# Second cross-attention, plain half: f16 parts of the probabilities turned by DMA in place of f32 transposes on TensorE; eight constant products in the last feed-forward; the folded value weights in another PSUM bank

## Chip, core and metric

One core of a Trainium2 chip runs the whole program. The metric is the device time of one execution in microseconds (us). TensorE's clock has two levels, 1.2 and 2.4 GHz; the profile gives the granted clock as a share of the higher one.

## The reference

Four layers, each a cross-attention to a small context and a feed-forward, run over x of 4 batches x 256 tokens x 256 features. The context has 4 x 64 rows of 64 features. The change lies in the second of the two attentions with "KC" weights (layer L2) and, by one line, in the last feed-forward. L2's attention, cut to what matters:

```python
q_hk = (hidden_q @ Wq.T).reshape(b, s, H, K)
q_big = einsum('bshk,hkq->bshq', q_hk, w_kc_q)
q_r = einsum('bshq,hqr->bhsr', q_big, W_qr)
k_r = einsum('bld,hdr->bhlr', kv_rope, W_kr)
attn = softmax(einsum('bhsr,bhlr->bhsl', q_r, k_r), axis=-1)
ctx_c = einsum('bhsl,bld->bhsd', attn, kv_rope)
ctx_lat = einsum('bhsd,hkd->bshk', ctx_c, w_kc_kv)
x = x + ctx_lat.reshape(b, s, H * K) @ Wo.T
```

There are 16 heads (8 pairs). Nothing in it depends on the position of the query, so for one batch the scores are x times one matrix of 256 x (16 heads x 64 keys), and the output is the probabilities times one matrix of (16 x 64) x 256. The kernel folds the weights with the context into these two matrices first.

## The kernel before

x is held as 8 tiles of 128 tokens by 256 features. Each engine runs its own list of instructions in order and is held back by semaphores alone; the order below is written out by hand. Most large products are made from f16 parts: a number times 64 is split into a high f16 part and a low one (the remainder), and high x high, high x low and low x high are added up.

**The fold** (`pe_fold2` at L871, `act_fold2` at L964, `dve_fold2` at L1003) takes the 8 pairs of heads in turn. For pair q TensorE multiplies the rotary weights (`folded`, L877), the keys of the pair before (`pe_keys2`, L943), the chain into the query weights (`chained`, L887), the values of all batches with the pair's value weights (`values`, L899), the query weights (`queries`, L906), and the next pair's value weights times the output weights (`pe_fold_values`, L695). In pairs 2 to 5 it also transposes two tiles of the normed x (`turned`, L913). ScalarE copies the values out of PSUM as f32 into `fold_f` (L968) and the high parts of the keys (L961); VectorE makes their low parts (L1000) and copies the value weights into `e_pair` (L1015). GpSimd has nothing to do in the fold but one power for the layer norm. Its GpSimd list is x_ready, `pool_ln`, `pool_plain`.

**The plain half** (`pe_plain` at L1240, `act_plain` at L1296, `pool_plain` at L1320, `dve_plain` at L1329) then takes 16 events n = (batch b, half of the heads, one of two tiles q). An event is 128 tokens x 512 (8 heads x 64 keys):

- TensorE: `scores(n)`, six f16 products of 512 columns (L1257 to L1259). The PSUM bank is free when event n-4 has been read.
- VectorE: `softened(n)`, the maximum (L1337) and the subtraction into SBUF (L1340); `summed(n)`, the sum (L1347) and its reciprocal (L1348), after the exponential.
- ScalarE: the exponential (L1303).
- GpSimd: the probabilities times the reciprocal (L1327).
- TensorE: `transposed(n)`, four f32 transposes (L1270); ScalarE copies them to `plain_pt` (L1310).
- TensorE: `output(n)`, four f32 products of 256 columns (L1282), each issued as two instructions.
- VectorE: `added` for each second event, x plus the result (L1353), and the statistics of the new tile (L256).

TensorE's list goes `scores(n)`, `transposed(n-2)`, `output(n-3)` for n = 1, 2, ...; VectorE's goes `softened(n)`, `summed(n)`. SyncE issues all DMAs: the weights of the heads, then those of the next layer (`sp_pre2`, `sp_first_chunk`), then the next feed-forward's. After the last output TensorE begins the next layer with transposes at L300 (`pe_pre2`). `pe_warm(n, bank)` (L304) issues n products of constants whose result nobody reads.

**The feed-forwards** (`pe_ffn` at L1455) take steps of one tile of 128 hidden features by half of the tokens. A step is `up`, twelve f16 products of 512 columns (L1472 to L1474), and `down` of a step LAG = 10 earlier, twelve f16 products of 256 columns (L1519 to L1521). `down` waits for the low parts that VectorE makes at L1682. Before the first `down` of a gated feed-forward TensorE waits for the copied gates:

```python
if st == LAG and f.gated:
    pe.wait_ge(s.gates, n)
if st >= LAG:
    down(st - LAG)
```

Of the kernel before, what the change touches and what calls it, by code (L numbers as in the profile page):

```python
# [18 lines left out]
P = 128  # L19
D = 256  # L20
KT = D // P
# [71 lines left out]
def build(nc, d, out):  # L93
    ctx = ExitStack()
    with ctx:
# [87 lines left out]
        plain_pt = [take(a, [1024])[0] for a in (10240, 13312)]  # L183
# [11 lines left out]
        def bank(n, k=1):  # L195
# [4 lines left out]
        kvs = Sems("kv", "rot ones")  # L200
# [8 lines left out]
        turns_before = {n: 2 * NT * n for n in range(4)}  # L209
        norms_before = {0: 0, 1: B, 2: B + 2 * NT, 3: B + 4 * NT}  # L210
# [3 lines left out]
               2: Sems("att2", "bt_ps bt e_ps e m_ps mh m f_ps f c_ps c dt_ps dt q s")}  # L214
# [173 lines left out]
        def pe_latent(n):  # L388
            pe, s, again, T0 = nc.tensor, lat, n // 3, turns_before[n]
            if n == 0:  # L390
                pe.wait_ge(kvs.ones, 1)
                pe_ones(28, 0)
# [43 lines left out]
            def transposed(m, i):  # L436
                pe.wait_ge(soft.p, T0 + 2 * m + i + 1)
                if m or i:
                    pe.wait_ge(soft.t, T0 + 2 * m + i)
# [4 lines left out]
            def values(b, q):  # L444
                pe.wait_ge(soft.t, T0 + 4 * b + 4)
# [61 lines left out]
        def act_latent(n):  # L507
            act, s, again, T0 = nc.scalar, lat, n // 3, turns_before[n]
# [29 lines left out]
            def evacuated(m, i):  # L538
                act.wait_ge(soft.t_ps, T0 + 2 * m + i + 1)
# [36 lines left out]
        def dve_latent(n):  # L576
            dve, s, again, me, T0 = nc.vector, lat, n // 3, own["dve"], turns_before[n]
# [5 lines left out]
            def softened(m, i):  # L583
# [5 lines left out]
                if m >= 2:  # L589
                    dve.wait_ge(soft.t_ps, T0 + 2 * m + i - 3)  # L590
                    dve.wait_ge(soft.sums, T0 + 2 * m + i - 3)
# [51 lines left out]
        fold_f = at_f.rearrange("p (b j c) -> p b j c", b=B, j=PAIRS)  # L643
        W_KCQ, W_Q, W_KV, W_O, W_KR, W_QR = 0, 256, 512, 576, 832, 896
# [31 lines left out]
        def pool_folded(n):  # L676
# [9 lines left out]
            else:  # L686
                x_ready(pool, 2 * n)
                pool_ln(2 * n)
                pool_plain()
                pool_pow(pre[2].ms, 1, rms_r[:], rms_e[:], pre[2].r, 0)  # L690

        def pe_fold_values(to, j):

            for h in range(2):
                ins = nc.tensor.matmul(PS[L * h:L * (h + 1), to, 0:D], head_w(j, h, W_KV, DC), head_w(j, h, W_O, D), start=True, stop=True)  # L695
            return ins
# [171 lines left out]
        def pe_fold2():  # L868
# [12 lines left out]
            def chained(q):  # L881
                pe.wait_ge(s.bt, q + 1)
                if 3 <= q < 3 + NT // 2:
                    pe.wait_ge(s.q, q - 2)
# [6 lines left out]
            def values(q):  # L891
                pe.wait_ge(s.e, q + 1)
                pe.wait_ge(s.f, 2 * q)
# [15 lines left out]
            def turned(j):  # L909
                for i in (2 * j, 2 * j + 1):  # L910
                    pe.wait_ge(ln.xn, 4 * NT + i + 1)
                    for k in range(KT):
                        ins = pe.transpose(PS[:, 3, (i % 2) * D + k * P:(i % 2) * D + (k + 1) * P], xn[:, i, k * P:(k + 1) * P], ident[:])  # L913
# [3 lines left out]
            x_ready(pe, 4, 5)  # L917
            pe_fold_values(6, 0).then_inc(s.e_ps, 1)
            pe_warm(4, 0)
            for q in range(PAIRS):  # L920
# [9 lines left out]
                if q + 1 < PAIRS:  # L930
                    pe.wait_ge(*heads_loaded(2, q + 1))
                    pe_fold_values(6, (q + 1) % RING).then_inc(s.e_ps, 1)
                if 2 <= q < 2 + NT // 2:
                    turned(q - 2)

# [26 lines left out]

        def act_fold2():
            act, s = nc.scalar, att[2]  # L964

            def values(q, c):
                act.wait_ge(s.f_ps, q + 1)
                act.activation(fold_f[:, c::2, q, :], PS[:, (5, 7)[c], :].rearrange("p (b c) -> p b c", b=2),  # L968
                               ACT.Copy).then_inc(s.f, 1)

            def values_weights(q):
                act.wait_ge(s.e_ps, q + 1)
                act.activation(e_pair, PS[:, 6, 0:D], ACT.Copy).then_inc(s.e, 1)

            values_weights(0)
            for q in range(PAIRS):
# [15 lines left out]
                if 2 <= q < 2 + NT // 2:  # L992
                    act.wait_ge(ln.xT_ps, ln_T_before[4] + 2 * (q - 2) + 2)
                    act.activation(plain_x[:, 0, :, 2 * (q - 2):2 * (q - 2) + 2, :], pair_ps(3), ACT.Copy, scale=SPLIT).then_inc(ln.xT, 1)
# [8 lines left out]
        def dve_fold2():  # L1003
            dve, s = nc.vector, att[2]
            for q in range(1, PAIRS):
# [7 lines left out]
                if ACT_PAIRS <= q + 1 < PAIRS:  # L1013
                    dve.wait_ge(s.e_ps, q + 2)
                    dve.tensor_copy(e_pair, PS[:, 6, 0:D]).then_inc(s.e, 1)  # L1015
                if 2 <= q < 2 + NT // 2:
                    j = q - 2
                    dve.wait_ge(ln.xT, ln_xT_before[4] + j + 1)
                    for k in range(KT):
                        ins = dve.scalar_tensor_tensor(plain_x[:, 1, k, 2 * j:2 * j + 2, :], pair_ps(3)[:, k, :, :], SPLIT,  # L1020
                                                       plain_x[:, 0, k, 2 * j:2 * j + 2, :], ALU.mult, ALU.subtract)
                    ins.then_inc(s.q, 1)

# [218 lines left out]

        def pe_plain():
            pe, s = nc.tensor, att[2]

            def scores(n):
# [1479 lines left out]
```

## Time and profile before

| | us |
|---|---|
| median of 3 runs | 1240.08 (1238.8 to 1242.91) |
| the profiled execution | 1244.71 |
| its span (first to last instruction) | 1242.8 |
| TensorE busy in the span | 1190.5 (96%) |
| VectorE busy | 916.2 (74%) |
| ScalarE busy | 505.1 (41%) |
| GpSimd busy | 393.3 (32%) |

Times inside the profile count from the start of the span. Matmuls overlap, so the duration of one is longer than the distance between two; the distance is the cost. PEld is the loading of weights into TensorE, which runs beside the products. "Idle before" is the time that an engine stood still in front of an instruction, with what released it.

### The profile page before, as it was taken

The numbers are of one execution on the slowest core, as the hardware profiler recorded it, in microseconds if no ns is written. First come the engines' busy times: TensorE is split into PE (matmuls) and PEld (weight loads), VectorE is DVE, ScalarE is ACT, GpSimd is POOL, SyncE is SP. The second block draws the span as 40 slices with busy tenths as digits, with TensorE's granted clock in tenths as the row PEclk, the third lists the DMA queues.
The fourth block names the chain that finished last, engine by engine and source line by source line (L and its number), as shares of the span: only waits on it lengthen the run. The fifth ranks groups of instructions, "written<-read, shape, count | busy, mean of one in ns | idle before, by whom it ended". The sixth has DMA issues, their size and how long they took to land.

```text
span 1242.8 us, 22004 instructions
## 1 busy us (share of the span) xinstructions
PE 1190.5 (96%) x8593; PEld 769.2 (62%) x8593; DVE 916.2 (74%) x1719; ACT 505.1 (41%) x1142; POOL 393.3 (32%) x397
## 2 busy tenths in 40 slices
PE   8899999999999999999999989999999998899998
PEld 4664559999745566555766745554556665455556
DVE  4778967777668777778657798887676587677776
ACT  3514460111223333334453346653334453455553
POOL 1540216565206333334103330001534051533330
PEclk9999999999999999999999999999999999899999
DMA  4040240000146444443230000003432100433441
GB/s 151 2 162 22 88 147 1 1 1 2 56 168 161 120 119 119 119 119 110 90 144 1 17 1 2 2 2 91 152 117 94 56 19 1 151 110 116 116 126 56
DMA packets 41542, 97.18 MB, mean 78 GB/s; under 512 B 5446, under 2 KB 18246, under 8 KB 39392
## 3 DMA queue, kind: packets, MB, share of 16 engines
q1 hardware_dynamic: 41440, 95.79, 24.8%
q8 instruction: 68, 1.11, 0.4%
q14 instruction: 34, 0.28, 0.1%
HBM read 94.35 MB, written 1.42 MB: 77 GB/s over the span
## 4 chain that ended last, share of the span: by engine, by line
PE 75%; DVE 15%; DMA 3%; issue 3%; ACT 2%; POOL 1%; SPq 0%; DVEq 0%; ACTq 0%; POOLq 0%
PE PS L1472 9%; PE PS L1473 9%; PE PS L1474 9%; PE PS L1519 5%; PE PS L1521 5%; PE PS L1520 5%; PE PS L1085 3%; PE PS L1103 2%; PE PS L307 2%; PE PS L1282 2%; PE PS L1071 2%; PE PS L1073 2%; PE PS L1072 2%; DMA w_stage<-in_up 1%; PE PS L2270 1%
## 5 line engine op out<-in xcount | busy, mean ns | idle before, releaser
L1729 POOL TENSOR_TENSOR arena<-arena,m_g 128x512 f32<-128x512 f32 x142 | 196.8, 1406 | 356.4 <-DMA m_g<-gate_rows 346.6
L1472 PE MATMUL PS<-arena 128*128 128x512 f16 x608 | 231.8, 381 | 3.0 <-DVE arena L1667 2.4
L1473 PE MATMUL PS<-arena 128*128 128x512 f16 x608 | 231.9, 381 | 0.0
L1474 PE MATMUL PS<-arena 128*128 128x512 f16 x608 | 231.7, 381 | 0.0
L1519 PE MATMUL PS<-arena 128*128 128x256 f16 x608 | 166.4, 274 | 7.8 <-DVE arena L1682 6.1
L1521 PE MATMUL PS<-arena 128*128 128x256 f16 x608 | 166.3, 274 | 0.0
L1520 PE MATMUL PS<-arena 128*128 128x256 f16 x608 | 166.3, 274 | 0.0
L1622 ACT ACTIVATE arena<-PS 128x512 f32<-128x512 f32 x112 | 66.8, 597 | 229.9 <-PE PS L1474 223.2
L1670 DVE SCALAR_TENSOR_TENSOR arena<-arena,PS 128x512 f32<-128x512 f32 x112 | 76.7, 685 | 80.9 <-ACT arena L1622 80.3
L1682 DVE TENSOR_TENSOR arena<-arena 128x512 f16<-128x512 f32 x142 | 125.2, 887 | 1.5 <-ACT arena L1633 1.0
L1474 PEld LDWEIGHTS PS<-arena 128*128 128x128 f16 x608 | 59.8, 98 | 72.5 <-issue 1.4
L1472 PEld LDWEIGHTS PS<-arena 128*128 128x128 f16 x608 | 59.8, 98 | 64.9 <-DVE arena L1667 3.8
L1473 PEld LDWEIGHTS PS<-arena 128*128 128x128 f16 x608 | 59.8, 98 | 58.4 <-issue 1.4
L1156 POOL TENSOR_TENSOR arena<-arena 128x256 f32<-128x256 f32 x96 | 67.6, 725 | 79.4 <-DVE arena L1186 79.3
L1633 ACT ACTIVATE arena<-arena 128x512 f16<-128x512 f32 x142 | 87.0, 618 | 1.9 <-PE PS L1521 1.7
L1673 DVE TENSOR_TENSOR arena<-arena,PS 128x512 f32<-128x512 f32 x112 | 77.0, 687 | 12.3 <-PE PS L1474 0.9
L1563 DVE SCALAR_TENSOR_TENSOR arena<-w_stage,arena 128x512 f16<-128x512 f32 x80 | 79.4, 994 | 6.0 <-ACT arena L1558 6.0
L1519 PEld LDWEIGHTS PS<-arena 128*128 128x128 f16 x608 | 59.5, 98 | 37.4 <-issue 9.1
L307 PE MATMUL PS<-causal_b,ident_b 128*128 128x512 bf16 x275 | 66.4, 380 | 3.9 <-DVE arena L2364 3.6
L1520 PEld LDWEIGHTS PS<-arena 128*128 128x128 f16 x608 | 59.6, 98 | 16.8
L1521 PEld LDWEIGHTS PS<-arena 128*128 128x128 f16 x608 | 59.7, 98 | 7.1
L2348 ACT ACTIVATE arena<-PS,arena 128x128 f32<-128x128 f32 (+1 forms) x128 | 52.0, 420 | 21.7 <-DVE arena L2117 21.5
(286 smaller groups left out, 2229.7 us busy)
## 6 DMA issues: line engine op xcount, KB each, us to landing
w_stage<-in_up SPq DMA_DIRECT2D x80, 256.0 KB, 2.9
m_g<-gate_rows SPq DMA_DIRECT2D x70, 256.0 KB, 4.2
arena<-in_heads SPq DMA_DIRECT2D x16, 1088.0 KB, 5.5
w_stage<-in_down SPq DMA_DIRECT2D x80, 128.0 KB, 2.1
m_g<-gate_rows SPq DMA_DIRECT2D x17, 512.0 KB, 3.9
m_g<-gate_rows SPq DMA_DIRECT2D x6, 448.0 KB, 3.9
m_g<-gate_rows SPq DMA_DIRECT2D x6, 384.0 KB, 4.0
m_g<-gate_rows SPq DMA_DIRECT2D x6, 320.0 KB, 4.2
```

Of the source, the lines that this page charges most:

```text
L307: nc.tensor.matmul(PS[:, free, :], ident_b[:], mask_lat, start=True, stop=True)
L1472: pe.matmul(to, w_hi, x_hi, start=(k == 0), stop=False)
L1473: pe.matmul(to, w_lo, x_hi, start=False, stop=False)
L1474: ins = pe.matmul(to, w_hi, x_lo, start=False, stop=(k == KT - 1))
L1519: pe.matmul(to, h_hi, w_hi, start=(c == 0 and i % 2 == 0), stop=False)
L1520: pe.matmul(to, h_hi, w_lo, start=False, stop=False)
L1521: ins = pe.matmul(to, h_lo, w_hi, start=False, stop=(last and i % 2 == 1))
L1563: nc.vector.scalar_tensor_tensor(up_w[:, c % 2, 1, :], up_in[:, c % 2, :], SPLIT, up_w[:, c % 2, 0, :], ALU.mult, ALU.subtract).then_inc(s ...
L1633: act.activation(hid_part(n, 0, st), m_b[:, st % PRODUCTS, :], ACT.Copy).then_inc(s.hi, 1)
L1673: dve.tensor_tensor(m_b[:, st % PRODUCTS, :], a, u_ps, ALU.mult).then_inc(s.prod, 1)
L1682: dve.tensor_tensor(hid_part(n, 1, st), m_b[:, st % PRODUCTS, :], hid_part(n, 0, st), ALU.subtract).then_inc(s.lo, 1)
L1729: pool.tensor_tensor(p, p, m_g[:, st // 2 % 2, st % 2, :], ALU.mult).then_inc(s.c, 1)
```

## The change

In the plain half the four f32 transposes of an event on TensorE and ScalarE's copy of them go. GpSimd now first multiplies the reciprocal by 64 (a tile of 128 x 8) and then the probabilities; ScalarE writes their high f16 part into `plain_parts`, GpSimd subtracts it for the low part, and SyncE issues one transposing DMA for both parts (128 x 1024 f16, 256 KB, from SBUF to SBUF). `output(n)` becomes twelve f16 products of 256 columns, and it stands five events behind `scores(n)` in TensorE's list instead of three. At most two of the DMAs are under way, as each waits for the one two before it. VectorE's order becomes `softened(n)`, `summed(n-1)`; its addition to x also undoes the scaling.

For that the folded values are split too: in the fold ScalarE copies each half of the values twice (f16 and f32, 32 copies instead of 16), and GpSimd subtracts (`pool_values_low`, 16 times 128 x 512). The folded value weights move from PSUM bank 6 to a free half of bank 3, the transposed x from bank 3 to bank 6; with it `chained` waits for `e_pair`, which so far only `values` did. The scores of event 0 are issued within pair 6 of the fold, before pair 7. Twelve constant products stand ahead of the first `output`, and eight behind the wait for the gates in the last feed-forward (n = 3).

The semaphore for the constant ones becomes VectorE's own, and the counts of transposes on TensorE are numbered without this stage. The core of the diff:

```diff
+        plain_parts = [take(a, [2, 512], F16)[0] for a in (14336, 14848, 12288, 12800)]
+        plain_pt = [take(a, [2, 4, P], F16)[0] for a in (10240, 10752, 13312, 13824)]
...
+                pool_values_low()
                 pool_plain()
...
             def chained(q):
                 pe.wait_ge(s.bt, q + 1)
-                if 3 <= q < 3 + NT // 2:
-                    pe.wait_ge(s.q, q - 2)
+                pe.wait_ge(s.e, q + 1)
...
             folded(0)
-            x_ready(pe, 4, 5)
-            pe_fold_values(6, 0).then_inc(s.e_ps, 1)
+            pe_fold_values(3, 0, D).then_inc(s.e_ps, 1)
...
+                if q == PAIRS - 2:
+                    pe.wait_ge(s.q, NT // 2)
+                    pe_plain_scores(0)
...
+        def pool_values_low():
+            pool, s = nc.gpsimd, att[2]
+            for q in range(PAIRS):
+                for c in range(2):
+                    pool.wait_ge(s.high, 2 * q + c + 1)
+                    pool.tensor_tensor(plain_f[:, 1, c::2, q, :], fold_copy(2 * q + c), plain_f[:, 0, c::2, q, :],
+                                       ALU.subtract).then_inc(s.f, 1)
...
-                act.activation(fold_f[:, c::2, q, :], PS[:, (5, 7)[c], :].rearrange("p (b c) -> p b c", b=2),
-                               ACT.Copy).then_inc(s.f, 1)
+                if 2 * q + c >= 4:
+                    act.wait_ge(s.f, 2 * q + c - 3)
+                from_ps = PS[:, (5, 7)[c], :].rearrange("p (b c) -> p b c", b=2)
+                act.activation(plain_f[:, 0, c::2, q, :], from_ps, ACT.Copy, scale=SPLIT)
+                act.activation(fold_copy(2 * q + c), from_ps, ACT.Copy, scale=SPLIT).then_inc(s.high, 1)
...
+            dve_plain_softened(0)
...
+        PLAIN_LAG = 5
...
+        def sp_plain():
+            sp, s = nc.sync, att[2]
+            for n in range(4 * B):
+                b, half, q = plain_event(n)
+                sp.wait_ge(s.lo, n + 1)
+                if n >= 2:
+                    sp.wait_ge(*turns_landed(n - 2))
...
+                sp.dma_start_transpose(plain_pt[n % 4].rearrange("p a j c -> p (a j) c"),
+                                       plain_parts[n % 4].rearrange("p a c -> p (a c)")).then_inc(turns_landed(n)[0], 16)
...
-            def transposed(n):
...
-                for j in range(4):
-                    ins = pe.transpose(PS[:, n % 2, j * P:(j + 1) * P], plain_half(q, half)[:, j * P:(j + 1) * P], ident[:])
...
             def output(n):
...
-                for j in range(4 * half, 4 * half + 4):
-                    ins = pe.matmul(PS[:, (5, 7)[q], 0:D], plain_pt[q][:, j * P:(j + 1) * P], fold_f[:, b, j, :],
-                                    start=(j == 0), stop=(j == PAIRS - 1))
...
+                if n == 0:
+                    pe_warm(12, 5)
+                pe.wait_ge(*turns_landed(n))
+                for j in range(4):
...
+                    pe.matmul(to, p_hi, f_hi, start=(half == 0 and j == 0), stop=False)
+                    pe.matmul(to, p_hi, f_lo, start=False, stop=False)
+                    ins = pe.matmul(to, p_lo, f_hi, start=False, stop=(half == 1 and j == 3))
...
-            for n in range(1, 4 * B + 3):
+            for n in range(1, 4 * B + PLAIN_LAG):
                 if n < 4 * B:
-                    scores(n)
-                if 2 <= n < 4 * B + 2:
-                    transposed(n - 2)
-                if n >= 3:
-                    output(n - 3)
+                    pe_plain_scores(n)
+                if n >= PLAIN_LAG:
+                    output(n - PLAIN_LAG)
...
-            def evacuated(n):
...
-                act.activation(plain_pt[q][:, half * 512:(half + 1) * 512], PS[:, n % 2, :], ACT.Copy).then_inc(soft.t, 1)
...
+            def high(n):
...
+                act.wait_ge(norm.pn, PLAIN_NORM_0 + n + 1)
                 if b:
+                    act.wait_ge(*turns_landed(n - 4))
+                act.activation(plain_parts[n % 4][:, 0, :], plain_half(q, half), ACT.Copy).then_inc(s.high, 1)
...
+            def low(n):
...
+                pool.wait_ge(s.high, 2 * PAIRS + n + 1)
+                pool.tensor_tensor(plain_parts[n % 4][:, 1, :], plain_half(q, half), plain_parts[n % 4][:, 0, :],
+                                   ALU.subtract).then_inc(s.lo, 1)
...
+                me.link(pool, pool.tensor_scalar(scaled, inverse, SPLIT, None, ALU.mult))
                 p = plain_half(q, half).rearrange("p (h l) -> p h l", l=L)
-                pool.tensor_tensor(p, p, over(small[:, q, 2, 8 * half:8 * half + 8], 2, L), ALU.mult).then_inc(norm.pn, 1)
+                pool.tensor_tensor(p, p, over(scaled, 2, L), ALU.mult).then_inc(norm.pn, 1)
+                if n:
+                    low(n - 1)
+            low(4 * B - 1)
...
-                    dve.wait_ge(soft.t_ps, PLAIN_0 + n - 3)
+                dve.wait_ge(s.lo, n - 3)
...
-                dve.tensor_tensor(tile, tile, PS[:, (5, 7)[q], 0:D], ALU.add).then_inc(soft.x, 1)
+                dve.scalar_tensor_tensor(tile, PS[:, (5, 7)[q], 0:D], UNSPLIT, tile, ALU.mult, ALU.add).then_inc(soft.x, 1)
...
-            for n in range(1, 4 * B + 4):
+            for n in range(1, 4 * B + 6):
+                if n >= 8 and n % 4 < 2:
+                    added((n - 8) // 4, n % 4)
                 if n < 4 * B:
-                    softened(n)
-                    summed(n)
-                if n >= 6 and n % 4 >= 2:
-                    added((n - 6) // 4, n % 2)
...
+                    dve_plain_softened(n)
+                if n <= 4 * B:
+                    dve_plain_summed(n - 1)
...
                 if st == LAG and f.gated:
                     pe.wait_ge(s.gates, n)
+                    if n == 3:
+                        pe_warm(8, 3)
...
             sp_first_chunk(2)
+            sp_plain()
             sp_ffn(2)
```

## Rows read from the trace of the kernel before

**Rows 1.** Windows: stretch, length, busy PE, PEld, DVE, ACT, POOL, clock, DMA share, GB/s.
```profile
660.00:696.00 36.00, 36.00 (x190) 26.08 (x188) 26.35 (x52) 11.17 (x21) 11.46 (x11) 1.00 0.00 1
...
608.00:646.00 38.00, 38.00 (x378) 26.68 (x379) 22.04 (x60) 21.49 (x44) 1.64 (x1) 1.00 0.50 180
...
184.00:190.00 6.00, 4.45 (x40) 3.37 (x36) 3.85 (x6) 1.08 (x2) 1.45 (x3) 1.00 0.21 74
```

**Rows 2.** Chain of waits, 598 to 722 us: start, duration, engine, tile, line.
```profile
657.17 1.99 PE PS L1282 x8
...
659.17 0.22 PE PS L1257
...
660.46 0.44 PE PS L1270 x4
...
663.92 0.44 PE PS L1270 x4
...
708.26 0.45 PE PS L300 x4
```

**Rows 3.** Groups by line, 646 to 708 us, VectorE: busy, mean ns, idle before.
```profile
L1347 DVE TENSOR_REDUCE small<-arena 128x8 f32<-128x512 f32 x16 | 11.0, 685 | 10.4 <-ACT arena L1303 10.4
...
L1340 DVE TENSOR_TENSOR arena<-PS,small 128x512 f32<-128x512 f32 x16 | 11.1, 691 | 0.5
...
L1337 DVE TENSOR_REDUCE small<-PS 128x8 f32<-128x512 f32 x16 | 10.8, 676 | 2.8 <-PE PS L1259 2.7
...
L1348 DVE RECIPROCAL small<-small 128x8 f32<-128x8 f32 x16 | 3.3, 203 | 0.6
...
L256 DVE BATCH_NORM_STATS2 stats<-x 128x6 f32<-128x256 f32 x7 | 3.0, 427 | 0.2
```

**Rows 4.** Groups by line and shape on GpSimd, whole span.
```profile
L1729 POOL TENSOR_TENSOR arena<-arena,m_g 128x512 f32<-128x512 f32 x142 | 196.8, 1406 | 356.4 <-DMA m_g<-gate_rows 346.6 <-DVE arena L1701 5.1 <-DVE arena L1673 4.7
...
L364 POOL TENSOR_TENSOR arena<-arena 128x256 f32<-128x256 f32 x32 | 23.8, 744 | 56.7 <-ACT arena L536 54.4
...
L368 POOL TENSOR_TENSOR arena<-arena 128x128 f32<-128x128 f32 x32 | 15.4, 480 | 2.5
...
L1327 POOL TENSOR_TENSOR arena<-arena,small 128x512 f32<-128x512 f32 x16 | 16.7, 1042 | 74.6 <-DVE small L1348 74.6
```

**Rows 5.** DMA issues: times issued, KB each, median us from issue to landing.
```profile
w_stage<-in_up SPq DMA_DIRECT2D x80, 256.0 KB, 2.9
...
w_stage<-in_down SPq DMA_DIRECT2D x80, 128.0 KB, 2.1
...
arena<-in_qkv SPq DMA_DIRECT2D x1, 768.0 KB, 6.5
```

**Rows 6.** Timeline, 640 to 652 us: start, duration, instruction, idle before it.
```profile
642.19 0.42 DVE L1015 COPY arena<-PS 128x256 f32<-128x256 f32 x1
...
643.81 1.10 PE L887 MATMUL PS<-arena 96*128 96x64 f32 x8
...
646.01 1.08 ACT L968 ACTIVATE arena<-PS 128x512 f32<-128x512 f32 x2 [0.99 <-PE PS L899]
...
649.66 1.29 DVE L1000 TENSOR_TENSOR arena<-PS,arena 128x512 f16<-128x512 f32 x2 [0.29 <-ACT arena L961]
```

**Rows 7.** Timeline of TensorE, 350 to 366 us, second feed-forward.
```profile
356.70 1.09 PE L1506 MATMUL PS<-ident,arena 128*65 128x128 f32 x8 [2.24 <-DVE arena L2029]
...
357.84 0.59 PE L1473 MATMUL PS<-arena 128*128 128x512 f16 x1
...
361.22 0.42 PE L1472 MATMUL PS<-arena 128*128 128x512 f16 x1
```

**Rows 8.** Timeline of TensorE, 1066 to 1088 us, last feed-forward.
```profile
1078.98 0.37 PE L1519 MATMUL PS<-arena 128*128 128x256 f16 x1 [3.36 <-DVE arena L1682]
...
1085.78 0.27 PE L1519 MATMUL PS<-arena 128*128 128x256 f16 x1
...
1087.09 0.38 PE L1472 MATMUL PS<-arena 128*128 128x512 f16 x1
```

## Prediction before the run

> **What bounds the kernel now.** I read the windows first. In the middle of the plain half TensorE is busy for all of 36 us, VectorE for 26.35, ScalarE for 11.17 and GpSimd for 11.46, at full clock and with the DMA engines empty [rows 1]. The chain of waits then gives the pace [rows 2]: the transposes of two events lie 3.46 us apart (660.46 and 663.92). The six score products run from 659.17 to 660.46, 1.29 or 0.215 each; the transposes take 0.44; so the eight instructions of an output take 3.46 - 1.29 - 0.44 = 1.73. The first output starts at 657.17, and TensorE leaves the last one at 708.26. The groups of VectorE are the next limit [rows 3]: 0.676 + 0.691 + 0.685 + 0.203 = 2.26 per event, and for each second event an addition and a statistics pass of some 0.43 each, together 2.68.
>
> In the last feed-forward TensorE stands still for 3.36 us in front of its first `down` (1078.98), and the clock is at 1.2 GHz behind it [rows 8]: twelve products of 256 and twelve of 512 columns take until 1085.78. At full clock the first twelve take 1.31 (1085.78 to 1087.09) and the others 12 x 0.215 = 2.58. So 6.80 - 3.89 = 2.9 us are lost.
>
> **The change, part by part.** *TensorE's products.* An output becomes twelve f16 products of 256 columns, 1.31 [rows 8], and the transposes go: 1.29 + 1.31 = 2.60 per event against 3.46. TensorE stops being the bound, as VectorE needs 2.68.
>
> *GpSimd.* Per event it gets a small scaling, the product it had (1.04) and a subtraction of 128x512 with two full inputs [rows 4]. From 0.480 for 128 columns and 0.744 for 256, 512 columns would take 1.27, and no columns 0.22. I take 1.27 and, with the wait for its own result, 0.30; the bounds are 1.04 and 1.41 for the subtraction (same size with one small input; same size beside busy engines) and 0.1 and 0.48 for the scaling. With some 0.13 for the two hand-overs: 0.30 + 1.04 + 1.27 + 0.13 = 2.74 per event. So GpSimd sets the pace, just ahead of VectorE and TensorE. ScalarE has room: one copy takes the place of another.
>
> *The DMA.* No row shows a transposing transfer. By size the nearest is the 256 KB load, 2.9 us from issue to landing; 128 KB land in 2.1, the slowest I take is a 768 KB load with 6.5 [rows 5]. I take 2.9 and keep 2.1 and 6.5. Two may be under way, so the rate is no limit up to twice the pace. But the landing lies in a loop: TensorE issues the scores of event n+6 behind output n, which waits for the turn of event n. From the first read of event n's scores: VectorE's own 1.37, the sum of the event before 0.89, the next event's 1.37, the own sum 0.89 and some 0.4 for an addition make 4.9; GpSimd's scaling and product 1.34; one pace, as the subtraction stands behind the next event's product; 1.27; the landing; output 1.31 and scores 1.29; hand-overs 0.3. That must fit into six paces, so the pace is at least (10.4 + landing) / 5: 2.66 at 2.9 us, hidden under GpSimd's 2.74; 2.92 at 4.2; 3.18 at 5.5; 3.38 at 6.5.
>
> The Trainium skill, "DMA: Bandwidth & Descriptors", section "Latency and other measured facts", gives 261 GB/s for transposing DMAs; an estimate from it is 1.0 us for the data of one, the same order as in plain loads, and by it the sum would stay as it is. No run here shows it yet.
>
> *The fold.* ScalarE makes 16 more copies of about 0.5 (two in 1.08 [rows 6]); in these 38 us it is busy for 21.49 [rows 1]. In the first two pairs it also makes the chain's copies, and there about 0.5 us in all comes onto TensorE's path; later it ends just as TensorE needs the next result. Bounds: 0, and 2 if a quarter of the copies comes onto the path. GpSimd's 16 subtractions, 20 us, lie in a stretch in which it had 1.64 [rows 1]. The earlier wait for `e_pair` costs nothing: the copy ends at 642.61, and the products it now holds start at 643.81 [rows 6]. The banks, the semaphore of the ones and the wait taken from the start (long fulfilled) are 0. The scores of event 0 are only moved, but they used to cover the 0.4 us copy in front of the last keys: 0.5 lost there. So VectorE's last low parts, which end at 650.95 [rows 6], end at 651.95.
>
> *The first output.* From there: the scores of event 1 read, 1.37; the sum of event 0, 0.89 (654.3); GpSimd goes on with event 1 before it subtracts for event 0: VectorE's next 2.26 gives 656.5, GpSimd's scaling and product 658.0, the subtraction 659.3; 2.9 for the turn: 662.3, where it was 657.17. So 5 us are lost at the start. Then fourteen paces of 2.74 and two outputs of 1.31: 703.3 against 708.26, a gain of **5.0**. VectorE's additions and the next layer follow the outputs as before; SyncE's list has the turns ahead of the next feed-forward's loads, but those wait for the weights' split behind this stage anyway.
>
> *The clock at the start.* TensorE goes through scores 2 to 5 in a row (652.0 to 657.2), then the twelve constant products (12 x 0.215 = 2.6, to 659.8), and stands still until 662.3, 2.5 us. In the second feed-forward 2.24 us of standing still were enough [rows 7]: from 357.84 to 361.22 eight products of 512 columns take 3.38 instead of 1.72, at 1.2 GHz. From 184 to 190 us TensorE stood still for 1.55 in all, and the clock stayed at 1.00 [rows 1]. By the nearest row the clock falls once: **1.7** lost. Bounds 0 and 2.9.
>
> *The last feed-forward.* The eight products run under the wait, 1.7 us, and leave 1.7 of the 3.36 as stand-still. That lies between 1.55 without a fall and 2.24 with one, nearer to the first; I take no fall: 2.9 back, all on TensorE's path, since it works without a gap from 1078.98 on. If it falls once, 1.2.
>
> Sum: -5.0 + 1.7 - 2.9 = -6.2 us. Against the profiled execution, 1244.7, that is 1238.5; it lies 4.6 above the median of the runs, so I put the sum to the median: 1240.1 - 6.2 = **1233.9 us**, 0.5% less.
>
> **The rivals.**
> 1. *The turns land late.* The place is the loop above. At 4.8 us the first output is at 664.2 and the pace 3.04: 664.2 + 42.6 + 2.6 = 709.4, a loss of 1.1 in place of the gain, which with the clock still leaves the whole level. At 6.5: 665.9 + 47.3 + 2.6 = 715.8, a loss of 7.5; with 1.7 and -2.9 that is +6.3, **1246.4 us, slower**. Above 0.3% from about 5.8 on. For it: a transfer that puts every element on another partition is unlike all loads of the trace, and 768 KB took 6.5 [rows 5]. Against: the DMA engines are empty here [rows 1].
> The Trainium skill, "Advanced Engine Details and Errata", section "DGE: Hardware vs Software", rates the transposes of hardware-made descriptors as worse than those made by GpSimd's software; no run here shows it.
> 2. *GpSimd is the bound by more.* With 0.48, 1.41 and slower hand-overs of 0.25 its pace is 3.18: the first output is at 662.7, the end at 709.8. With the clock and the feed-forward: +0.3, **1240.4 us**, no change. For it: it now has two of three steps of every event. Against: L1327 keeps 1.04 beside a busy VectorE [rows 4].
> 3. *The eight products don't do what they are there for*, the clock falls all the same: the gain there is 1.2 or 0, and the whole -4.5 to -3.3, **1236 us**.
>
> **How the numbers follow.** My forecast has 0.45, with its own range 1230 to 1237; a still quicker one (landing 2.1, no fall at the start, VectorE's pace: 1230) belongs to it. Rival 3 has 0.2, rival 2 0.18, rival 1 0.17, most of that above 1243.8. Faster by over 0.3% (below 1236.4; about what a measurement of this kernel can tell) takes the forecast and half of rival 3: 0.55. Slower by over 0.3% is the greater part of rival 1: 0.15. Within 0.3%: 0.30. The range reaches from 1229.5, where all bounds are good (landing 2.1, VectorE's pace, no fall, no loss in the fold), to 1244.5, which holds rivals 2 and 3 and rival 1 up to a landing of 5.9.
>
> **What would show it.** After the change: outputs 2.7 to 2.8 us apart, GpSimd busy nearly all the time between them, turns landing after some 3 us, the first output 5 us later, a stretch at 1.2 GHz behind it, and none behind the wait in the last feed-forward. The forecast is wrong if TensorE waits for turns that land after 4 us or more, or if GpSimd's subtraction takes much more than 1.3.

## The result and the profile after

| | us, median (lowest to highest) |
|---|---|
| kernel before, 11 runs beside the changed one | 1243.08 (1238.80 to 1246.16) |
| changed kernel, 11 runs | 1237.72 (1235.27 to 1240.31) |
| ratio | 0.996, 95% interval 0.9946 to 0.9973 |

The interval is a gain of 3.4 to 6.7 us. The changed kernel was timed a second time among the experiments, with 0.9977 (0.9962 to 0.9992). The mean of the two ratios, 0.9969, is 3.9 us of 1243, about the bound of 0.3% that the prediction drew. The forecast was -6.2 us, counted from a median before of 1240.1, which more runs put at 1243. The profiled execution of the changed kernel took 1237.29 us (span 1235.5).

The windows come first, as in [rows 1]; same columns.

```profile
608.00:646.00 38.00, 37.06 (x358) 25.63 (x354) 21.17 (x46) 26.61 (x57) 17.56 (x15) 1.00 0.50 180
660.00:696.00 36.00, 32.44 (x213) 20.79 (x214) 28.83 (x65) 14.09 (x24) 29.94 (x39) 0.95 0.52 91
```

In the middle of the plain half TensorE is busy for 32.44 us of 36 where it was busy for all; VectorE (28.83) and GpSimd (29.94) follow it closely. The clock is below 1.00 and the DMA engines, empty before, are half busy with the turns (the transposing DMAs). In the fold ScalarE has 5 us more and GpSimd 16.

The chain of waits through the first output and at the next layer's first transposes, beside [rows 2]:

```profile
654.93 0.24 POOL small L1378
655.25 1.04 POOL arena L1380
656.29 1.12 POOL arena L1371
657.43 3.19 DMA arena<-arena
660.67 0.28 PE PS L1328
...
703.00 0.45 PE PS L302 x4
```

The first output waits for GpSimd's scaling and product of event 1, then for its subtraction for event 0, then 3.19 us for the turn. The next layer begins at 703.00 where it began at 708.26.

GpSimd's groups in 646 to 706 us (busy, mean ns, idle before), beside [rows 4]:

```profile
L1371 POOL TENSOR_TENSOR arena<-arena 128x512 f16<-128x512 f32 x16 | 18.5, 1158 | 0.0
L1380 POOL TENSOR_TENSOR arena<-arena,small 128x512 f32<-128x512 f32 x16 | 16.7, 1042 | 1.3
L1378 POOL TENSOR_SCALAR small<-small 128x8 f32<-128x8 f32 x16 | 3.7, 233 | 8.7 <-DVE small L1403 8.4
```

The turns' line (duration of an issue: smallest, median, largest), and from issue to landing:

```profile
L1285 SPq DMA_TRANSPOSE arena<-arena x16: 1232/1232/1362, 657.4 to 698.2; - x16
...
DMA to landing us min/median/max: 3.0/3.1/4.7
```

The subtraction takes 1.158 us, the product its old 1.042, and a turn lands after 3.1 us, in one case 4.7 (1.232 is SyncE's time to issue one).

TensorE's timeline after the first output (start, duration):

```profile
661.55 0.27 PE L1330 MATMUL PS<-arena 128*128 128x256 f16 x1
...
662.53 0.63 PE L1307 MATMUL PS<-arena 128*128 128x512 f16 x1
...
665.29 0.27 PE L1328 MATMUL PS<-arena 128*128 128x256 f16 x1
...
666.49 0.38 PE L1307 MATMUL PS<-arena 128*128 128x512 f16 x1
```

After a stand-still of 2.01 us the products run at full clock for about 1 us, then at 1.2 GHz (0.63 in place of 0.38 for 512 columns) until 665.3, for 3.4 us. In the last feed-forward, in place of [rows 8]:

```profile
1069.78 0.38 PE L1531 MATMUL PS<-arena 128*128 128x512 f16 x1
1070.21 1.67 PE L309 MATMUL PS<-causal_b,ident_b 128*128 128x512 bf16 x7
1072.47 0.27 PE L1576 MATMUL PS<-arena 128*128 128x256 f16 x1 [0.59 <-DVE arena L1741]
```

Of the stand-still 0.59 us is left, and the clock stays up.

**Where the profiled pair differs.** The spans differ by 7.3 us. The starts of matching TensorE instructions in the two timelines lie together until the second feed-forward. There the profile of before has the fall of [rows 7], that of after has none behind 2.08 us of the same stand-still: 2.1 us, in code that the change does not touch. The fold with the plain half (from the chain's first product, 607.83 before and 605.66 after, to the next layer's first weight product, 709.77 and 704.51) took 101.94 and 98.85: 3.1 us. The last feed-forward, from [rows 8]'s fall on, gave 1.7. The first 2.1 can't be the change's, so all profiles are compared below by stages that start and end at the same instructions.

### The profile page after: what moved, and what is told of

Read it like the earlier page. It is cut to its first block, busy times and chain, and to the rows that moved or that the text cites. A ratio compares the mean times of both kernels' runs of the same rounds, so it can differ in the third digit from the quotient of the medians.

```text
span 1235.5 us, 22109 instructions
## 1 busy us (share of the span) xinstructions
PE 1175.9 (95%) x8582; PEld 757.4 (61%) x8613; DVE 918.2 (74%) x1719; ACT 513.5 (42%) x1158; POOL 432.4 (35%) x445
## 4 chain that ended last, share of the span: by engine, by line
PE 74%; DVE 17%; issue 3%; ACT 2%; POOL 2%; DMA 2%; SPq 0%; DVEq 0%; ACTq 0%; POOLq 0%
PE PS L1529 9%; PE PS L1531 9%; PE PS L1530 9%; PE PS L1576 5%; PE PS L1578 5%; PE PS L1577 5%; PE PS L1109 3%; PE PS L1127 2%; PE PS L309 2%; PE PS L1095 2%; PE PS L1097 2%; PE PS L1096 2%; PE PS L2329 1%; DVE small L590 1%; PE PS L417 1%
## 5 line engine op out<-in xcount | busy, mean ns | idle before, releaser
L1732 DVE TENSOR_TENSOR arena<-arena,PS 128x512 f32<-128x512 f32 x112 | 77.0, 687 | 11.9 <-PE PS L1531 0.3
```

The costliest lines, as they stand in the source:

```text
L1732: dve.tensor_tensor(m_b[:, st % PRODUCTS, :], a, u_ps, ALU.mult).then_inc(s.prod, 1)
```

## The experiments

Stage times, us, each the difference of the starts of two TensorE instructions in the profile of that kernel. FFN2: the transposes of the second feed-forward's gates to the fold. Plain: as above. Self: from there to the last four products of the self-attention's tiles. Last: from the last eight products of the last latents to the last L1472 (an up product) of the last feed-forward. FFN2 and Self are the same code in all. The kernels of the lower lines are described at their experiments.

```
kernel                      FFN2    Plain    Self     Last
before                     251.13  101.94  124.21   182.35
before, again              250.21  101.93  124.17   180.64
changed                    249.08   98.85  124.21   180.60
changed, again             249.35   97.76  125.85   182.21
without the 8              248.98   98.06  124.19   180.12
without the 8, again       249.01   97.75  125.84   181.34
before with the 8          250.07  101.92  124.19   181.45
21 products, not 12        249.37   98.15  124.18   180.47
lag 6                      249.90   95.21  124.18   181.89
turn in halves             249.49  102.94  125.87   181.02
no scaling on GpSimd       249.01   95.97  124.22   182.65
scaling twice              249.01   99.94  124.21   181.31
v1                         250.10   92.67  125.80   181.29
v2                         249.75   92.66  125.83   179.02
```

The plain stage agrees to 0.02 us among the three profiles without the change. The other stages vary by up to 2 us in untouched code.

**1. The change without the eight products, and the eight alone.**

```diff
                     pe.wait_ge(s.gates, n)
-                    if n == 3:
-                        pe_warm(8, 3)
```

(The other kernel is the one before with these two lines put in.)

> The changed kernel without the 8 constant products of the last feed-forward; all else stays. Theory (the plain half and the fold are worth about -3.1 us in the profiled pair, 708.26 - 703.00 less the 2.18 that lay before the fold; the products about -1.8 us): -2 to -4 us against the kernel before, that is 1.2 to 2.9 us slower than the full change, and the profile shows a stand-still of about 3.4 us ahead of the down products of the last feed-forward with half the clock behind it. Rival A (the products do nothing, the whole gain is the plain half): -5 us. Rival B (the plain half is worth nothing, the products and chance are the gain): 0 us.

> The kernel before with only the 8 constant products added. Theory: -1.2 to -2.9 us (1.7 of the 3.4 us stand-still become work, the products behind it run at full clock). Rival A: 0 us. Rival B: -5 us. In the profile: a stand-still under 1.8 us in front of the first down products and a granted clock of 1.00 behind it; in the profile of before it was 3.36 us and then half the clock for some 6.8 us.

Without the eight: 1239.15 us, ratio 0.9975 (0.9960 to 0.9990), a gain of 3.1 us (1.2 to 5.0); the theory had 2 to 4. The eight alone: 1243.62 against 1243.55, ratio 1.0000 (0.9986 to 1.0013). The expected stand-still of 3.4 us with half the clock behind it did not come; TensorE's timeline without the eight:

```profile
1070.37 0.38 PE L1531 MATMUL PS<-arena 128*128 128x512 f16 x1
1073.11 0.27 PE L1576 MATMUL PS<-arena 128*128 128x256 f16 x1 [2.37 <-DVE arena L1739]
1073.22 0.27 PE L1577 MATMUL PS<-arena 128*128 128x256 f16 x1
```

And with the eight alone, the place and an earlier one:

```profile
1053.49 0.39 PE L1472 MATMUL PS<-arena 128*128 128x512 f16 x1 [2.37 <-DVE arena L1669]
...
1054.64 0.63 PE L1474 MATMUL PS<-arena 128*128 128x512 f16 x1
...
1076.31 1.67 PE L307 MATMUL PS<-causal_b,ident_b 128*128 128x512 bf16 x7
1078.72 0.27 PE L1519 MATMUL PS<-arena 128*128 128x256 f16 x1 [0.73 <-DVE arena L1684]
```

The products fill the stand-still (0.73 left), but the wait ends when VectorE ends, so by itself that gives no time; and the clock fell at 1054, behind another stand-still. Rival A's 0 fits; of the theory's -1.2 to -2.9 only the weak end, up to -1.7, lies within the interval.

**2. The same two and the kernel before once more.**

> The changed kernel once more, on the same chip as the next. Theory (the clock falls in some executions and not in others, so a profiled pair shows chance falls): the time from the first product of the fold's chain to the next stage is 98.85 us again if the clock falls at the first output and 98.1 us if it does not; the stages that the change does not touch come out within 2 us of the first profile. Median -4 to -6 us against before.

> The changed kernel without the 8 constant products once more. Theory (the products cost 0.1 to 0.4 us and give back 2.2 us in those executions in which the clock would fall behind the stand-still): 0.5 to 2 us slower than the changed kernel of the same call. Rival A (the products do nothing): 0. The prediction's figure: 2.9 us slower.

> The kernel before once more, for the places at which its clock falls. Theory (chance of the execution): the falls need not be those of the first profile, ahead of the second feed-forward's gates and of the last feed-forward's first down products; the fold and the plain half take 101.9 us again, to 0.1. Rival (the falls belong to the kernel): the same two places, 3.4 and 6 us.

Changed: 1241.66 us, ratio 0.9977 (0.9962 to 0.9992), slower than expected. Without the eight: 1239.64, ratio 0.9970 (0.9958 to 0.9983). So the two pairs give the eight 1.5 and then -0.7 thousandths; the mean, 0.4, is 0.5 us with about 1.8 to either side. The forecast's 2.9 is outside that, zero is not. The kernel before, last feed-forward, this time:

```profile
1080.45 0.27 PE L1519 MATMUL PS<-arena 128*128 128x256 f16 x1 [2.31 <-DVE arena L1682]
1080.56 0.27 PE L1520 MATMUL PS<-arena 128*128 128x256 f16 x1
```

It stands still for 2.31 us and keeps its clock. Neither fall of the first profile came back: the falls belong to the execution, not to the kernel. Twelve executions of the changed kernel on one chip differ too, with mean granted clocks of 0.994 to 0.999. And the self-attention, untouched, had one in the changed kernel's second profile. The windows:

```profile
725.00:735.00 10.00, 7.71 (x36) 4.40 (x36) 9.83 (x21) 4.12 (x11) 2.55 (x6) 1.00 0.00 0
735.00:745.00 10.00, 8.71 (x52) 4.16 (x47) 6.30 (x14) 4.46 (x22) 0.00 (x0) 0.83 0.01 2
```

And TensorE's timeline there:

```profile
735.64 2.76 PE L309 MATMUL PS<-causal_b,ident_b 128*128 128x512 bf16 x6 [0.33 <-issue]
...
738.77 1.89 PE L309 MATMUL PS<-causal_b,ident_b 128*128 128x512 bf16 x8
```

Six constant products take 2.76 us at half clock, eight take 1.89 behind it; the stage takes 125.85 in place of 124.2.

**3. Covering the stand-still ahead of the first output.**

```diff
-                    pe_warm(12, 5)
+                    pe_warm(21, 5)
```

> The changed kernel with 21 constant products in place of 12 ahead of the first output of the plain half: 9 x 0.21 = 1.9 us of work into the 2.01 us for which TensorE stood still there. Theory (the fall of the clock at 662.1 is what the stand-still costs beyond itself, 3.4 us at half clock = 1.7 us): 1 to 2.1 us faster than the changed kernel, -6 to -7.1 us against before; first output still at 660.7, clock 1.00 in 656 to 696. Rival (the next event's scores would have waited anyway, since VectorE and GpSimd bound the plain half): same as the changed kernel, -5 us. Third: the products end after the turn has landed: 0 to 0.5 us slower than the changed kernel.

1238.79 us, ratio 0.9967 (0.9953 to 0.9981): no gain over the changed kernel. TensorE's timeline:

```profile
656.64 4.48 PE L309 MATMUL PS<-causal_b,ident_b 128*128 128x512 bf16 x20
661.16 0.28 PE L1328 MATMUL PS<-arena 128*128 128x256 f16 x1
```

The stand-still is full, the first output comes as late after the fold's start as in the changed kernel (661.16 - 606.17 = 55.0, 660.67 - 605.66 = 55.0), and the stage takes 98.15. Where the changed kernel's clock did not fall, with the eight or without, it takes 97.75 to 98.06. So there is nothing for the products to win but a fall where one comes, and that costs 98.85 - 98.0 = 0.8 us. The theory's 1 to 2.1 us failed.

The 0.8 is what is left of more. The third output of the changed kernel starts 61.91 us behind the chain's first product, in the kernel without the eight, whose clock stayed up, 60.22: up to there the fall cost 1.7. But that kernel then waits ahead of its fourth output for a turn that landed only after 4.82 us:

```profile
669.63 0.28 PE L1328 MATMUL PS<-arena 128*128 128x256 f16 x1 [0.97 <-DMA arena<-arena]
```

So at the fourth output only 0.55 is left (64.51 against 63.96). All four profiles of this plain half at full clock have such a wait, of 0.86 to 1.14 us, there or one output earlier.

**4. Outputs six events behind.**

```diff
-        PLAIN_LAG = 5
+        PLAIN_LAG = 6
...
-                if n >= 8 and n % 4 < 2:
-                    added((n - 8) // 4, n % 4)
+                if n >= 9 and (n - 1) % 4 < 2:
+                    added((n - 9) // 4, (n - 1) % 4)
...
```

> The changed kernel with the outputs six events behind the scores instead of five, and the additions to x one event later. Theory (TensorE waits for the first turn with work at hand): the scores of event 6, 1.30 us, fill part of the 2.01 us stand-still, the clock stays up or falls later; all later events come about 1.3 to 3 us sooner; the wait of 1.1 to 1.5 us ahead of each of the last outputs stays, as GpSimd sets it: 1.3 to 3 us faster than the changed kernel, -6.3 to -8 us against before. Rival (the loop through GpSimd and the turn sets the pace, so that an event started sooner only waits longer): 0 to +1.3 us against the changed kernel.

1237.11 us, ratio 0.9947 (0.9928 to 0.9966); the stage takes 95.21, 2.8 less, as the theory had it. TensorE's timeline:

```profile
658.54 2.54 PE L309 MATMUL PS<-causal_b,ident_b 128*128 128x512 bf16 x11
661.79 0.28 PE L1328 MATMUL PS<-arena 128*128 128x256 f16 x1 [0.72 <-DMA arena<-arena]
```

GpSimd's timeline there:

```profile
658.49 0.23 POOL L1378 TENSOR_SCALAR small<-small 128x8 f32<-128x8 f32 x1
658.81 1.04 POOL L1380 TENSOR_TENSOR arena<-arena,small 128x512 f32<-128x512 f32 x1
659.81 1.16 POOL L1371 TENSOR_TENSOR arena<-arena 128x512 f16<-128x512 f32 x1
660.93 0.23 POOL L1378 TENSOR_SCALAR small<-small 128x8 f32<-128x8 f32 x1
```

The scores of event 6 run in the stand-still, and GpSimd now goes on without a pause for the first seven events, 660.93 - 658.49 = 2.44 us per event. That is its own pace; in the changed kernel it waited for VectorE in between (8.4 us in the group's row above).

**5. What the turn and GpSimd cost.**

```diff
-            return (s.turn0, s.turn1)[n % 2], 16 * (n // 2 + 1)
+            return (s.turn0, s.turn1)[n % 2], 32 * (n // 2 + 1)
...
-                sp.dma_start_transpose(plain_pt[n % 4].rearrange("p a j c -> p (a j) c"),
-                                       plain_parts[n % 4].rearrange("p a c -> p (a c)")).then_inc(turns_landed(n)[0], 16)
+                for a in range(2):
+                    sp.dma_start_transpose(plain_pt[n % 4][:, a, :, :], plain_parts[n % 4][:, a, :]).then_inc(turns_landed(n)[0], 16)
```

> The changed kernel with each turn issued as two transposing DMAs, one for the high parts and one for the low, in place of one for both. Measure: the time from the first product of the fold's chain to the first product of the third feed-forward's front (98.1 us for the changed kernel where no clock fell, 101.9 before). One issue took 1.23 us on SyncE, so the second half should land some 1.2 us later, 4.3 us after the first issue. Theory of the prediction (five paces span the loop through the turn, 3.9 us per us of landing): +4.7 us, 102.8. Rival (TensorE's own 2.60 us per event fills the middle, the landing counts once ahead of the first output and once at the last): +1.2 to +2.4 us, 99.3 to 100.5. If an issue of half the size takes half the time: half of either.

The three kernels of this section were run once each (1246.13, 1239.36 and 1241.90 us, against a median of 1241.86 for nine runs of before), so they are compared by this stage alone. Turns in halves: 102.94 us; less the 0.8 to 1.7 of a fall that this profile has at 662 to 665, 101.2 to 102.1: +3.3 to +4.1. The chain of waits ahead of the first output:

```profile
658.04 1.32 SPq L1286
659.36 0.05 issue
659.41 2.50 DMA arena<-arena
661.95 0.32 PE PS L1328
```

The second half lands 658.04 to 661.91 = 3.87 us after the first issue, 0.7 more than the 3.19. At the prediction's 3.9 us per us that is 2.7; the rival's share is less. What is missing fits SyncE, which now issues two of 1.27 us (the median) per event, 2.54 of the 2.6: the last two outputs start 2.60 apart, and 1.32 in the changed kernel. How the rest divides stays open.

```diff
-                me.link(pool, pool.tensor_scalar(scaled, inverse, SPLIT, None, ALU.mult))
...
-                dve.scalar_tensor_tensor(tile, PS[:, (5, 7)[q], 0:D], UNSPLIT, tile, ALU.mult, ALU.add).then_inc(soft.x, 1)
+                dve.scalar_tensor_tensor(tile, PS[:, (5, 7)[q], 0:D], 1.0 / SPLIT, tile, ALU.mult, ALU.add).then_inc(soft.x, 1)
```

(the product then takes `inverse`). In the other kernel the scaling stands twice:

```diff
                 me.link(pool, pool.tensor_scalar(scaled, inverse, SPLIT, None, ALU.mult))
+                me.link(pool, pool.tensor_scalar(scaled, inverse, SPLIT, None, ALU.mult))
```

> The changed kernel without the small multiplication by 64 on GpSimd ahead of each normalisation (the probabilities are split unscaled, and the final factor is 1/64 in place of 1/4096): 0.31 us less per event on GpSimd. Same measure, 98.1 us to start from. Theory of the prediction (GpSimd sets the pace of 14 events): -4.3 us, 93.8. Rival (TensorE and VectorE set it in the middle, 2.6 to 2.9 us per event, GpSimd only ahead of the first output, two events, and at the end, two or three): -0.6 to -1.5 us, 96.6 to 97.5.

> The changed kernel with that small multiplication done twice: 0.31 us more per event on GpSimd, 2.75 us in place of 2.44. Same measure, 98.1 us to start from. Theory of the prediction: +4.3 us, 102.4. Rival: +0.6 to +1.5 us, 98.7 to 99.6; if 2.75 just passes what TensorE and VectorE take, up to 100.5.

95.97 and 99.94: -2.0 and +2.0 against the mean of the four changed stages at full clock, 97.9 (97.76, 98.06, 97.75, and 98.15 with the covered wait). That is 6.5 times 0.31 us, between the theory's 14 and the rival's two to five, as if GpSimd set the time in six or seven of the 16 events. Counted from the chain's first product and against the first profile without the eight, the kernel without the scaling starts its first output 0.3 us sooner, the fourth (the one that waits for the late turn) 1.4, the tenth still 1.4 and the last 2.1. So GpSimd counts at the beginning and at the end. In the middle it is not the pace: without the eight, seven of the 15 distances between outputs are 2.60 to 2.62, TensorE's own.

**6. The parts put together.** v1: lag 6, no scaling, and the last subtraction on VectorE. v2: v1 and constant products in two stand-stills elsewhere. The last subtraction (SyncE's last turn waits for it in place of GpSimd's count), then v2's own edit:

```diff
-            low(4 * B - 1)
...
+                    b, half, q = plain_event(4 * B - 1)
+                    dve.wait_ge(s.high, 2 * PAIRS + 4 * B)
+                    dve.tensor_tensor(plain_parts[3][:, 1, :], plain_half(q, half), plain_parts[3][:, 0, :],
+                                      ALU.subtract).then_inc(s.dt, 1)
...
```

```diff
                 if n == 1:
-                    pe_warm(16, 6)
+                    pe_warm(22, 6)
...
+                if st == 3 and n == 3:
+                    pe_warm(10, 3)
                 if st >= 1:
                     pe.wait_ge(s.a if product_first(n, st - 1) else s.prod, f.steps0 + st)
```

> The outputs six events behind (95.2 us by the same measure, where GpSimd ran without a pause at 2.44 us per event), together with the unscaled split (0.31 us less per event on GpSimd) and the last subtraction on VectorE. If GpSimd is now the pace: -0.31 x 13 = -4.0 and -0.8 at the end, 90.4 us; if TensorE's 2.60 and VectorE's 2.1 to 2.9 us take over at once: -1.5 to -2.5, 92.7 to 93.7. Against the kernel before: -8 to -12 us.

> The last kernel (outputs six events behind, unscaled split, last subtraction on VectorE) with constant products in two more stand-stills that the change did not touch: 22 in place of 16 ahead of the transposes of the second feed-forward's gates (1.5 to 2.2 us of stand-still in the profiles so far, a fall of the clock behind it in 1 of 10), and 10 ahead of the fourth feed-forward's fourth up product (2.37 us in every profile, a fall behind it in 6 of 10). Theory (a stand-still of some 2 us is followed by a fall in some executions, and costs 1 to 2 us when it is; the waits end when VectorE ends, whatever TensorE does meanwhile): no fall at either place, 1 to 2 us faster than the kernel without the two, -8 to -10 us against before. Rival (the constant products end later than the wait, or the fall comes at the next stand-still): 0 to +0.5 us.

v1: 1235.64 us, ratio 0.9948 (0.9934 to 0.9961); v2: 1231.42, ratio 0.9904 (0.9887 to 0.9921), the fastest kernel here, 11.9 us less than before by the ratio. The window 662 to 684 us of v1:

```profile
662.00:684.00 22.00, 22.00 (x156) 15.03 (x154) 20.62 (x44) 10.56 (x19) 19.02 (x19) 1.00 0.62 113
```

The same window with lag 6 alone:

```profile
662.00:684.00 22.00, 20.91 (x145) 13.92 (x144) 19.49 (x41) 10.54 (x18) 20.36 (x26) 1.00 0.58 108
```

In v1 TensorE is busy all the time: its 2.60 per event is the pace, as the second case of the expectation had it (92.67). With lag 6 alone it is so too in this window, but for one wait of 1.09 us (at 668.27), for a turn that landed after 4.79; in v1 that turn landed after 3.06. Of the 2.5 us between the two stages 0.3 come at the first output, 1.25 at this wait and 1.0 behind the last scores.

As a whole v1 gains 6.5 us (4.8 to 8.2) against before, short of the expected 8 to 12 and no more than lag 6 alone; partly that is a fall in its self-attention (125.80). v2's plain stage is the same. Its profile wins in Last, 179.02, the lowest of all. The stand-still of 2.37 us that all other profiles have there is gone, with the fall that 9 of the 13 have behind it. At the same up product some 8 us behind that place, v2 is 26.24 us into the stage, the profiles without a fall 26.32 to 26.34 and those with one 27.84 to 28.02: a fall costs 1.5 to 1.7 there, and the products win nothing where none comes. The rest of v2's gain in Last comes later in the stage and stays open. v2 was timed with five runs and beside v1 only through the kernel before; the 5.5 us between the two ratios are more than the expected 1 to 2.

## Why the prediction came out as it did

1. *TensorE per event, 2.60*: right. v1, where nothing else holds it, is full at that pace. That TensorE would stop being the bound was wrong.
2. *GpSimd sets the pace with 2.74*: mis-sized, and with it the bound. It takes 2.44, as the subtraction was 1.16 (forecast 1.27) and the scaling with its hand-overs less. So it lies below TensorE's 2.60, and counts at the beginning and the end, with a weight of six or seven events, not 14. That from first to last output 42.3 us passed (660.67 to 703.00) against the forecast 41.0 is no proof of the pace: it is made of TensorE's 2.60, waits for turns and a slow tail. Behind the last scores (from 688.11) TensorE waits 1.1 to 1.5 us ahead of four of its six outputs, for GpSimd and the turn, the first time for a late one (4.7).
3. *The turn, 2.9*: nearly right, 3.1, but one or two of the 16 land after 3.5 to 4.9 in each profile. Without the eight one such pushes its output, and the scores behind it, back by 1.1 us. The prediction named TensorE's waiting for turns of 4 us or more as a sign that it is wrong, and for these few it waits; rival 1, in which all are late, did not come. What the late ones coincide with is in the last section. The Trainium skill, "DMA: Bandwidth & Descriptors", section "Latency and other measured facts", gives 261 GB/s (for transposing DMAs with a non-contiguous middle dimension), an estimate of 1.0 us for the data. Halving the data took the landing from 3.1 to 2.5, so by an estimate from these 128 KB are 0.6 and 256 KB 1.2, some 220 GB/s, a little less than the page's figure.
4. *The fold, +1.0*: the last low parts end 44.92 us behind the chain's start (605.66 to 650.58), 43.12 before: +1.8 in place of +1.0. The chain of the last pair starts 38.59 behind the first in place of 35.98; less the 1.4 of the scores of event 0, which now stand ahead of it, that is 1.2, all in the first two pairs (forecast 0.5). The other 0.6 is the wait of 0.53 ahead of the last keys, which those scores used to cover (forecast 0.5). The first output is at 55.0 behind the chain's start, forecast 54.5.
5. *The plain half, -5.0 and +1.7 for the clock, -3.3 together*: measured -3.1 with a fall and -3.9 to -4.2 without. That the sum held is luck in part. The gain at full clock is one us smaller: the fold's further 0.8 and the late turns, against a pace that is TensorE's 2.60 in place of 2.74. The fall cost its 1.7 up to the third output, as forecast, but the wait for a late turn, which the profiles without a fall have next, takes half of it back, and 0.8 is left. And the fall comes only in 2 of the 7 profiles that have this stand-still (1.7 to 2.7 us).
6. *The last feed-forward, -2.9*: the step that failed. The prediction took a fall that one profile of before shows for a property of the kernel. Of the four profiles without the eight only that one has it. The products cover the stand-still as forecast, and their worth is the cost of a fall times how often it comes; runs with them and without can't be told apart. The rule that a stand-still of 1.55 us keeps the clock and one of 2.24 loses it, drawn from [rows 1, 7], was wrong too: 2.31, 2.37 and 2.58 us kept it here, and at the place of [rows 7] 2.42 and 2.63 did in other profiles.

So the change is worth 3 to 4 us by its plain half, and the forecast gain of 6.2 was some 2 us too large by the last feed-forward. That the time itself came out 3.8 us above 1233.9 is mostly the median of before, 1240.1 from three runs and 1243.1 from eleven.

## What to carry to other kernels

Compare stages cut at the same instructions before explaining a difference of two profiles; a fall of the clock seen in one execution is to be looked for in a second before a gain is built on it. When a step in a loop over engines is made cheaper, see how far apart its consumer stands: one event more of distance gave 2.8 us where covering the wait gave none. Then ease the engine that runs without a pause, until the one with the real work is full; and look for single late transfers before a wait is put down to an engine.

## What was not expected of the hardware

The clock falls behind the same stand-still in some executions and not in others: behind 2.37 us ahead of the last feed-forward's fourth up product in 9 of 13 profiles, in the self-attention, behind a pause of 1.06 us and shorter ones, in 5 of 14. The clock does not explain the whole spread: in the second timing of the changed kernel runs with a mean granted clock of 0.997 took 1237.88 to 1243.16 us.

The late turns come at two places of the plain half, and the core loads instructions then. In the ten profiles with one DMA per event 19 of 160 turns landed after 3.5 us or more. Within each of these 19 the DMA trace has a packet of 16 KB of the queue for instructions; of the other 141 none took over 3.3, and five have such a packet too. The late turn of the changed kernel, 686.3 to 689.2 us (packets of that queue, MB, share of the DMA engines; times issued, us to landing):

```profile
q8 instruction: 1, 0.02, 2.4%
...
arena<-arena SPq DMA_TRANSPOSE x1, 4.7
```

The kernel before has two such packets in its plain half as well (675.6 and 689.9), so they don't come from the turns. That the load holds up the landing is not shown: no run moved it.

VectorE's subtraction of two SBUF tiles takes 0.68 us, but up to 1.76 in the profile of before (smallest, median and largest of a line):

```profile
L1682 DVE TENSOR_TENSOR arena<-arena x142: 676/684/1759, 376.6 to 1233.3; 128x512 f16<-128x512 f32 x142
```

The one ahead of [rows 8]'s wait is such a case: 1.75 from 1077.08, while GpSimd runs two products in a row from 1077.02. So the stand-still there has another length in each profile (2.31 to 3.36). In the plain half VectorE's passes kept their 0.67 to 0.69 beside GpSimd [rows 3]; they read PSUM or one tile. The Trainium skill, "GPSIMD Engine Reference", section "1. Specifications", says that GpSimd's SBUF interfaces are shared with VectorE and that instructions with two SBUF inputs contend; these rows agree, and no experiment here took GpSimd away to show it.
